# Feature attention: scores in PSUM, the first pair's product on VectorE, four value tiles behind the angles' products

## The edit

The scores are kept in PSUM instead of SBUF. VectorE makes the product of the first pair's features, and GpSimd those of the other seven. In `feature_products`, eight of the twelve value tiles stay where they were, and four follow the angles' products on TensorE and the copies of the turned vectors on ScalarE.

```diff
--- before.py
+++ after.py
@@ -1551,6 +1551,7 @@
 
     NH = PAIRS * QKH
     FIRST = GROUPS * SOLVE_TILES + sum(ROUTED_TILES)
+    EARLY = 8
     MAGIC = 1.5 * 2.0 ** 23
     PI = float(np.float32(np.pi))
     TWO_PI_HI = 6.28125
@@ -1599,7 +1600,7 @@
 
             pe.wait_ge(s.biased, 2 * PAIRS)
             pe.wait_ge(k.fv.v_w, 16)
-            for x in range(PRODUCT_TILES):
+            for x in range(EARLY):
                 made.product(pe, x, 0)
             pe.wait_ge(s.ready, 1)
             for turn in range(PAIRS + 1):
@@ -1621,12 +1622,14 @@
                     last = nc.tensor.matmul(ps[0:PT, 4 + p % 4, i * 64:(i + 1) * 64],
                                             rotT[:, p % 2, i * PT:(i + 1) * PT], rdiag[:], start=True, stop=True)
                 last.then_inc(s.feat, 1)
+            for x in range(EARLY, PRODUCT_TILES):
+                made.product(pe, x, 0)
 
         @block.scalar
         def _(act):
             for y in range(made.SLOTS):
                 made.load(act, y)
-            for x in range(PRODUCT_TILES):
+            for x in range(EARLY):
                 made.evict(act, x, PRODUCT_TILES)
             act.wait_ge(s.ssqm, 1)
             nc.scalar.activation(norm[:], ssqm[:], ACT.Sqrt).then_inc(s.norm, 1)
@@ -1635,6 +1638,8 @@
                 if p >= 2:
                     act.wait_ge(s.feat, p - 1)
                 nc.scalar.copy(rotT[:, p % 2, :], ps[:, p % 2, 0:3 * PT]).then_inc(s.copied, 1)
+            for x in range(EARLY, PRODUCT_TILES):
+                made.evict(act, x, PRODUCT_TILES)
             act.wait_ge(s.ready, 2)
             nc.scalar.activation(k.feat[:], near[:], ACT.Sin).then_inc(s.sined, 1)
             made.finish(act, PRODUCT_TILES)
@@ -1695,33 +1700,38 @@
     QN, KN = AH * AD, AHKV * AD
     with ExitStack() as ctx:
         prod = sb(nc, ctx, "fm_prod", [PT, 2, AH, AHKV, AD])
-        score = sb(nc, ctx, "fm_score", [PT, 2, AH, AHKV])
         prod2 = sb(nc, ctx, "fm_prod2", [PT, AH, AD, AHKV])
         mixed = sb(nc, ctx, "fm_mixed", [PT, PAIRS, AH, AD])
         again = sb(nc, ctx, "fm_again", [PT, PAIRS, HID])
         ps = pb(nc, ctx, "fm_ps", 4)
         ps_v = pb(nc, ctx, "fm_psv", 2)
+        score = ps[0:PT, 0:2, 0:AH * AHKV].rearrange("q s (h g) -> q s h g", h=AH)
         FIRST = GROUPS * SOLVE_TILES + sum(ROUTED_TILES) + PRODUCT_TILES
         TILES = BATCH * NKT - FIRST
         made = ContextValues(nc, k, t, k.fv, ctx, "fm", ps_v, (FIRST, FIRST // 2), PRODUCT_TILES)
-        s = sems(nc, ctx, "fm", "prod scored prod2 mixed out back turned copied")
+        s = sems(nc, ctx, "fm", "own prod scored prod2 mixed out back turned copied")
         block = ctx.enter_context(nc.Block())
+
+        def products(p):
+            feat = k.feat[:, p * QKH:(p + 1) * QKH, :]
+            return (prod[:, p % 2], feat[:, 0:AH, :].unsqueeze(2).broadcast_to([PT, AH, AHKV, AD]),
+                    feat[:, AH:, :].unsqueeze(1).broadcast_to([PT, AH, AHKV, AD]))
 
         @block.gpsimd
         def _(pool):
-            for p in range(PAIRS):
+            for p in range(1, PAIRS):
                 if p >= 2:
                     pool.wait_ge(s.scored, p - 1)
-                feat = k.feat[:, p * QKH:(p + 1) * QKH, :]
-                nc.gpsimd.tensor_tensor(prod[:, p % 2], feat[:, 0:AH, :].unsqueeze(2)
-                                        .broadcast_to([PT, AH, AHKV, AD]),
-                                        feat[:, AH:, :].unsqueeze(1).broadcast_to([PT, AH, AHKV, AD]),
-                                        ALU.mult).then_inc(s.prod, 1)
+                nc.gpsimd.tensor_tensor(*products(p), ALU.mult).then_inc(s.prod, 1)
 
         @block.vector
         def _(dve):
             for p in range(PAIRS):
-                dve.wait_ge(s.prod, p + 1)
+                if p == 0:
+                    nc.vector.tensor_tensor(*products(p), ALU.mult).then_inc(s.own, 1)
+                    dve.wait_ge(s.own, 1)
+                else:
+                    dve.wait_ge(s.prod, p)
                 nc.vector.tensor_reduce(score[:, p % 2], prod[:, p % 2], AX.X, ALU.add).then_inc(s.scored, 1)
                 dve.wait_ge(s.scored, p + 1)
                 dve.wait_ge(s.mixed, p)
```

## What the kernel has to compute

```python
def softmax_kernel(x, R):                       # x: one head of 16 numbers
    x = x / maximum(sqrt(sum(x * x, -1)), 1e-6)
    p = einsum('...d,ed->...e', x, R)           # 8 angles
    return concatenate([sin(p), cos(p)], -1) / sqrt(F)

q, k = rotary(x @ Wq.T + bq), rotary(x @ Wk.T + bk)   # 16 and 8 heads
qp, kp = softmax_kernel(q, R), softmax_kernel(k, R)
kv  = einsum('bhsf,bhsd->bsfd', kp, v)
out = einsum('bhsf,bsfd->bhsd', qp, kv)
y   = out.reshape(b, s, HID) @ Wo.T + bo
```

## The kernel as it stood

| what | value |
|---|---|
| time, median of 3 (lowest to highest) | 3401.99 us (3399.2 to 3405.24) |
| time of the profiled execution | 3408.52 us |
| its span in the profile | 3406.7 us |
| granted TensorE clock, mean | 0.931 |
| TensorE busy | 2984.4 us (88%) |
| VectorE, ScalarE, GpSimd busy | 1921.5, 1217.5, 1223.8 us |
| `feature_products`, from its first matmul to its sine's end | about 1687 to 1762.6 us of the span |
| `feature_mix`, from its first GpSimd product to its last transpose | 1765.4 to 1860.7 us of the span |

### Profiler output for the unedited kernel

One profiled execution on the slowest core, in us unless ns is written; L12 is line 12 of the kernel. 1 busy time (PEld: TensorE's weight loads), 2 busy tenths in 40 slices (PEclk: granted clock), 3 DMA queues, 4 the chain that ended last, 5 costly groups with the idle time before them and its releaser, 6 DMA issues. The chain is left out here.

```text
span 3406.7 us, 45201 instructions
## 1 busy us (share of the span) xinstructions
PE 2984.4 (88%) x14908; PEld 2215.0 (65%) x14908; DVE 1921.5 (56%) x2956; ACT 1217.5 (36%) x2028; POOL 1223.8 (36%) x962
## 2 busy tenths in 40 slices
PE   6989998989989888959768768999999999999768
PEld 4548646754855574539534337888888888888665
DVE  5755765576566652222366546666666666666451
ACT  2332332323233321111122325555555555555330
POOL 2304231431333040022123346655655565554110
PEclk9999899989998998969879889999999999999979
DMA  1250043015103406758426221212222121221110
GB/s 41 68 147 8 13 121 94 14 35 153 34 20 80 135 8 281 310 198 278 166 95 183 97 105 52 76 61 79 66 75 71 61 77 61 82 67 53 38 38 11
DMA packets 256700, 311.15 MB, mean 91 GB/s; under 512 B 84560, under 2 KB 191008, under 8 KB 250672
## 3 DMA queue, kind: packets, MB, share of 16 engines
q1 hardware_dynamic: 195760, 193.44, 17.8%
q10 hardware_dynamic: 55920, 77.12, 7.1%
q0 software_dynamic: 4800, 37.63, 3.2%
HBM read 237.62 MB, written 73.29 MB: 91 GB/s over the span
## 5 line engine op out<-in xcount | busy, mean ns | idle before, releaser
L2250 POOL TENSOR_TENSOR gx_krms_sb<-gx_kmean_sb,minus_half_sb 125x4 f32<-125x4 f32 x192 | 194.0, 1010 | 437.7 <-DVE gx_kmean_sb L2297 437.6
L2118 PE MATMUL gx_ps_k<-ga_wk_sb,ga_piece_sb 128*125 128x512 f32 x1152 | 320.9, 417 | 7.6 <-PEq L1804 6.6
L2141 PE MATMUL gx_ps_s<-gx_khalf_sb,gx_qhalf_sb 128*112 128x500 f32 x1152 | 296.3, 402 | 27.8 <-issue 16.9
L2171 PE MATMUL gx_ps_o<-gx_pT_sb,gx_val_sb 125*128 125x224 f32 x1536 | 314.7, 355 | 0.1
L2311 DVE TENSOR_REDUCE gx_negmax_sb<-gx_ps_s 112x1 f32<-112x1500 f32 x128 | 220.3, 1721 | 151.7 <-PE gx_ps_s L2141 151.6
L2171 PEld LDWEIGHTS gx_ps_o<-gx_pT_sb,gx_val_sb 125*128 125x128 f32 x1536 | 280.7, 190 | 0.5 <-ACT gx_pT_sb L2197 0.5
L2141 PEld LDWEIGHTS gx_ps_s<-gx_khalf_sb,gx_qhalf_sb 128*112 128x112 f32 x1152 | 196.4, 177 | 80.9 <-issue 23.5
L2270 POOL TENSOR_TENSOR gx_khalf_sb<-gx_kT_sb,gx_khalf_sb 128x1500 fp32r<-128x1500 f32 x64 | 217.1, 3392 | 80.1 <-ACT gx_khalf_sb L2237 80.1
L2118 PEld LDWEIGHTS gx_ps_k<-ga_wk_sb,ga_piece_sb 128*125 128x125 f32 x1152 | 208.9, 191 | 47.3 <-issue 6.9
L2295 DVE TENSOR_REDUCE gx_kssq_sb<-gx_ksq_sb 125x4 f32<-125x512 f32 x192 | 131.7, 686 | 187.6 <-ACT gx_ksq_sb L2206 186.2
L475 PE MATMUL gv_psv<-gv_wv_sb,gv_vraw_sb 128*128 128x512 f32 x480 | 223.6, 612 | 14.8 <-ACT gv_vstage_sb L483 13.0
(11 more groups left out here) (326 smaller groups left out, 5854.3 us busy)
## 6 DMA issues: line engine op xcount, KB each, us to landing
gx_val_sb<-values_hbm SPq DMA_DIRECT2D x64, 768.0 KB, 4.8
values_hbm<-gv_vstage_sb ACTq DMA_DIRECT2D x120, 256.0 KB, 2.1
ca_kv_sb<-c_ctx SPq DMA_DIRECT2D x16, 1536.0 KB, 10.7
ca_kvT_sb<-c_ctxT SPq DMA_DIRECT2D x16, 1500.0 KB, 14.8
ga_raw_sb<-x_ctxT SPq DMA_DIRECT2D x48, 500.0 KB, 5.4
gv_vraw_sb<-c_pieces ACTq DMA_DIRECT2D x60, 256.0 KB, 2.8
values_hbm<-fm_vstage_sb ACTq DMA_DIRECT2D x44, 256.0 KB, 2.5
scratch_q<-gq_qT_sb SPq DMA_DIRECT2D x8, 896.0 KB, 3.6
```

Of the source, the lines that this page charges most:

```text
L2118: last = nc.tensor.matmul(ps_k[0:KT, tile % 2, :], piece[:, slot, a, c, lo:lo + KT], wk[:, b, c, :], start=((c, a, b) == terms[0]), stop=( ...
L2141: last = nc.tensor.matmul(ps_s[0:PT, b, 0:KS], qhalf[:, j, of_q, 2 * h:2 * h + 2, :], khalf[:, h // 2 % 2, of_k, b * KS:(b + 1) * KS], sta ...
L2171: last = nc.tensor.matmul(ps_o[:, 0, 0:2 * PT], val[0:KT, h // 2 % 2, x, :], pT[:, x], start=(x == 0), stop=(x == NKT - 1))
L2250: nc.gpsimd.tensor_tensor(krms[:, tile % 2], kmean[:, tile % 2], k.minus_half[0:KT, 0:4], ALU.pow)\
```

## A guess before measuring

VectorE's chain of dependent steps was taken to bound the first block, but not to end the second, where transposes follow the last value tile. Sum: 3402.0 - 5.8 + 0 = 3396.2 us; predicted 3396, range 3390 to 3401.

## Measured

New time over old: 0.9981, so close to no change.

| | before | after |
|---|---|---|
| time, median of 20 runs each (lowest to highest) | 3403.81 us (3395.54 to 3410.76) | 3398.64 us (3387.28 to 3403.92) |
| ratio, with its 95% interval | 1 | 0.9981 (0.9972 to 0.9990) |
| time of the profiled execution | 3408.52 us | 3403.92 us |
| its span | 3406.7 us | 3402.1 us |

The kernel became faster by 0.19%, between 0.10 and 0.28%; of 3404 us that is 6.5 us, between 3.4 and 9.5. (The ratio is not that of the two medians, which lie 5.2 us apart.)

A forecast was written before the change was run, and what follows sets the result against it.

The forecast's parts named there:

- The table load moves ahead of the sums: First block, ScalarE: the square root's table load starts at about 1720.1, done by 1721.4, before the sums; 5.8 us come off.
- The four tiles fit ahead of the sine: First block: four moved tiles, 7.0 us at full clock or 13.9 at 0.50, fit into some 11 us free before the sine.
- The second block counts zero: Second block: VectorE's chain is not what ends, so PSUM scores and first product change the time by zero, give or take 3 us.
- The way to slower: Four tiles at half clock give back 3 us, bunched small stores cost some 10 more, ending at 3409 us; chance of slower 0.08.
- over ten microseconds: Second block: slack between the read-back's issue at 1842.02 and the transposes at 1858.55, to cover the scores' and first product's effect.
- give or take 3 us: Second block: allowance around the zero effect, for shifted stores.

## Afterwards

### Why the prediction was right

The prediction said: VectorE waits 6.19 us for a square root that stands behind twelve value-tile evictions on ScalarE; with four of them moved the wait falls to about 0.4; the second block adds nothing; so 5.8 us less, 3396 us. The main cause of the measured outcome is that wait. It fell to 0.43 us, and the first block (`feature_products`, counted from its first value-tile matmul to the sine's end) became 5.76 us shorter, 51.69 us instead of 57.45, against a measured gain of 6.5 us (3.4 to 9.5). The 3396 were counted down from a median of three runs, 3401.99; twenty runs gave 3403.81 before and 3398.64 after. The median after lies 2.4 us above the forecast, and 1.8 of that is the base.

- **The table load moves ahead of the sums.** Predicted start 1720.1 us, in the trace 1720.05; the load ended 1.1 us before the sums were ready. With only the tiles moved, and the second block (`feature_mix`) as before, the first block took the same 51.70 us and the kernel 3397.6 us against 3407.42, ratio 0.9974 (0.9965 to 0.9983). With only the square root moved ahead of the ninth eviction, and all tiles left in place on TensorE, the wait was 0.43 us as well. So what counts is the order on ScalarE: a table load and a short function behind evictions that need nothing from them.
- **The four tiles fit ahead of the sine.** Predicted were 7.0 us at the full clock, 13.9 at half, a clock that rises on the way, and some 11 us of room. They took 8.61 us, at a mean granted clock of 0.82, and ScalarE still waited 2.16 us for the sine's input. With eight tiles behind, the same kind of matmuls took 15.72 us, the sine had to wait for its table, and the first block was 56.66 us long, only 0.8 under before: four tiles fit into the room, eight do not.
- **The second block counts zero.** With scores in PSUM and VectorE's first product alone, all twelve tiles ahead, the kernel took 3405.78 us against 3407.42, ratio 1.0000 (0.9988 to 1.0011), so zero within some 4 us. Two reasons show in the traces. The block ends with its 44 value tiles: the first transpose starts behind the last of them, 12.0 us after the read-back was issued. And the chain through VectorE did not get shorter (72.0 us before, 72.4 after), because its multiplication with the values stayed at 3.6 to 3.7 us; the time taken from GpSimd's products, 7.97 to 4.53 us, became GpSimd's wait for VectorE.
- **The way to slower did not come.** It needed the four tiles at half clock throughout, and scores that finish faster and so bunch the small stores. The clock rose, and the scores did not finish faster. The 10 us that it put on bunched stores are shown by no run here.

Two sizes of the prediction were loose, both for the second block. Its slack of "over ten microseconds" was counted from the issue of the read-back. Before, that transfer landed 8.5 us after its issue, so some 8 of the 16.5 us were left; they were not needed. And "give or take 3 us" holds for the block's length, 89.1 to 94.1 us over six kernels with either form, but that is as large as the whole effect: the difference of the two profiles (3.5 us in favour of the change) would have been taken for a gain, had the part not been run alone. It came from the last three value tiles. TensorE idled 4.08 us ahead of them before and 2.91 after, for an eviction that waited for a store, and they then took 8.45 us at a granted clock of 0.61 against 5.66 at 1.00. With the new second block alone they took 7.79 us behind an idle time of 4.16, so this does not follow from the scores' place.

What the change left lying: TensorE idles 8.62 us between its eighth tile and the transposes, and the angles' products behind that run at a granted clock of 0.50, as before. With only the square root moved the idle time was 0.55 us and the clock 1.00, and from the normalised vectors to VectorE's first step on the angles it took 8.43 us instead of 14.20. The two savings, 5.76 and 5.77 us, make up the 11.52 us by which that first block is shorter (57.45 to 45.93), and the kernel took 3391.63 us against 3407.42, ratio 0.9955 (0.9941 to 0.9968). Moving the square root alone is thus the better change: it saves the same wait and keeps TensorE busy up to the transposes.

### What to carry to other kernels

When an engine waits for a short function of another, look at what stands ahead of that function in the other engine's program, a table load included, and move the function forward before moving the work away. Filler work on TensorE was worth most here where it closed an idle stretch ahead of a chain of small matmuls: behind 0.55 us of idle time that chain took 8.43 us at the full granted clock, behind 7.51 us it took 14.20 at half. A part that frees an engine which is not last shows up as that engine's new wait; run such a part alone before a difference between two profiles is put down to it.

### What was new about the hardware

VectorE and GpSimd held each other up for almost whole instructions here. First before, then after:

```profile
1782.40 3.64 DVE L1728 TENSOR_TENSOR fm_prod_sb<-fm_score_sb,fa_vals_sb 112x2048 f32<-112x2048 f32 x1
1782.44 7.98 POOL L1716 TENSOR_TENSOR fm_prod_sb<-fa_feat_sb 112x2048 f32<-112x2048 f32 x1 [0.21 <-DVE fm_score_sb L1725]
```

```profile
1759.52 4.48 POOL L1725 TENSOR_TENSOR fm_prod_sb<-fa_feat_sb 112x2048 f32<-112x2048 f32 x1 [78.90 <-POOLq L1559]
1759.53 6.62 DVE L1731 TENSOR_TENSOR fm_prod_sb<-fa_feat_sb 112x2048 f32<-112x2048 f32 x1 [5.61 <-PEq L1559]
...
1768.51 3.67 DVE L1738 TENSOR_TENSOR fm_prod_sb<-fm_ps,fa_vals_sb 112x2048 f32<-112x2048 f32 x1
1768.56 4.53 POOL L1725 TENSOR_TENSOR fm_prod_sb<-fa_feat_sb 112x2048 f32<-112x2048 f32 x1 [4.56 <-DVE fm_ps L1735]
```

Before, GpSimd's product began 0.04 us behind VectorE's multiplication and took 7.98 us, which is nearly the 3.64 of VectorE and the 4.48 that GpSimd needs undisturbed. Both first products after the change were issued within 0.01 us (1759.52 and 1759.53); GpSimd took 4.48 us and VectorE 6.62, which is those 4.48 and 2.14 more. The Trainium skill, "SBUF — State Buffer", section "Who interferes with whom", says that a VectorE instruction with two SBUF inputs contends with a GpSimd instruction that reads SBUF, and that with at most one SBUF input, outside the two-port modes, it does not. The trace agrees on both: with one of VectorE's inputs moved to PSUM, GpSimd's products fell from 7.97 to 4.53 us (medians), though both engines' instructions still started together.

Moving the scores to PSUM did not make VectorE's own multiplication faster: 3.63 us before, 3.67 after, for 2048 elements per partition. A product of the same size on features took some 2.14 us, if VectorE waited for all of GpSimd's above; no trace has it undisturbed. The values are read with a step of 16 elements in the slow one; whether that is the reason wasn't tried.

The switch of ScalarE's table cost 1.28 us and nothing besides in these traces: before, the load began at 1727.06 and the square root at 1728.35. The Trainium skill, "ScalarE: Activation LUTs", section "What ACT_TABLE_LOAD costs", states about 1283 ns for the load, which agrees, and a further drain of about 1380 ns, for 2.66 us in all. No trace here shows the drain: with eight tiles behind the angles' products, the load began 0.40 us after the last eviction's end and the sine 0.01 us after the load's, so here the measured 1.28 us decides.
